# The causal mask of the diagonal block: a select by GpSimd on the exponentials in place of a matmul on the scores

**Trace summary.** One profiled execution on the slowest core, in us unless ns is written; L12 is line 12 of the kernel. 1 busy time (PEld: TensorE's weight loads), 2 busy tenths in 40 slices (PEclk: granted clock), 3 DMA queues, 4 the chain that ended last, 5 costly groups with the idle time before them and its releaser, 6 DMA issues.

```text
span 3535.8 us, 48580 instructions; the slowest of 8 cores (3487.4 to 3535.8 us)
## 1 busy us (share of the span) xinstructions
PE 3464.4 (98%) x19240; PEld 1864.7 (53%) x19240; DVE 1144.8 (32%) x1232; ACT 867.4 (25%) x1119; POOL 299.2 (8%) x432
## 2 busy tenths in 40 slices
PE   6999999999999999999999999999999999999998
PEld 3444444555555555444446666666666666444464
DVE  3256661465565656600102720000000000112126
ACT  2132221466666666600001320000000000000005
POOL 1000000112112111300001100000000000000000
PEclk9999999999999999999999999999999999999999
DMA  9833235122322123244536853333333333424348
GB/s 234 200 124 96 86 124 186 36 48 60 63 58 46 36 51 63 41 79 75 80 57 110 180 115 64 61 72 72 72 71 61 61 72 72 90 51 91 60 90 299
DMA packets 104783, 319.09 MB, mean 90 GB/s; under 512 B 30432, under 2 KB 51808, under 8 KB 83808
## 3 DMA queue, kind: packets, MB, share of 16 engines
q0 software_dynamic: 40896, 194.00, 30.8%
q1 hardware_dynamic: 63648, 121.79, 10.7%
HBM read 461.51 MB, written 48.23 MB: 144 GB/s over the span
## 4 chain that ended last, share of the span: by engine, by line
PE 93%; DMA 5%; DVE 1%; issue 1%; ACT 0%; SPq 0%; POOL 0%; DVEq 0%; ACTq 0%; POOLq 0%
PE pp L721 28%; PE pp L545 14%; PE pp L733 14%; PE pp L632 12%; PE pp L464 6%; PE pp L479 6%; PE pp L595 2%; PE pp L580 2%; PE pp L597 2%; PE pp L578 2%; DMA X2DR<-ytm 2%; PE pp L491 2%; DMA VDR<-vst 1%; DMA xs<-xb 1%; DMA wv<-wvd 0%
## 5 line engine op out<-in xcount | busy, mean ns | idle before, releaser
L721 PE MATMUL pp<-attn,slabs 128*128 128x384 bf16 x6144 | 1000.5, 326 | 0.0
L721 PEld LDWEIGHTS pp<-attn,slabs 128*128 128x128 bf16 x6144 | 600.7, 98 | 395.8
L545 PE MATMUL pp<-xto,wq 128*128 128x384 bf16 x3072 | 559.5, 326 | 0.2 <-ACT q L883 0.2
L632 PE MATMUL pp<-ring,attn 128*128 128x512 bf16 (+1 forms) x2592 | 505.5, 357 | 0.0
L908 ACT ACTIVATE pex<-pp,bsb 128x1024 bf16<-128x1024 f32 (+1 forms) x384 | 411.4, 1075 | 251.5 <-PE pp L580 205.7
L733 PE MATMUL pp<-ring,x 128*128 128x512 bf16 (+1 forms) x2268 | 442.1, 355 | 0.0
L545 PEld LDWEIGHTS pp<-xto,wq 128*128 128x128 bf16 x3072 | 299.1, 98 | 241.7 <-issue 9.6
L632 PEld LDWEIGHTS pp<-ring,attn 128*128 128x128 bf16 x2592 | 253.5, 98 | 240.3 <-issue 2.6
L733 PEld LDWEIGHTS pp<-ring,x 128*128 128x128 bf16 x2268 | 221.9, 98 | 213.9
L1146 DVE TENSOR_TENSOR acc<-acc,pex 128x1024 f32<-128x1024 f32 x232 | 285.0, 1228 | 110.1 <-ACT pex L908 105.7
L1181 DVE SCALAR_TENSOR_TENSOR x<-pp,bsb,silst 128x384 bf16<-128x384 f32 x84 | 51.9, 617 | 785.7 <-PE pp L721 785.7
(11 more groups left out here) (96 smaller groups left out, 2107.6 us busy)
## 6 DMA issues: line engine op xcount, KB each, us to landing
slabs<-wgd POOLq DMA_DIRECT2D x64, 1024.0 KB, 9.6
wq<-wqd POOLq DMA_DIRECT2D x32, 1024.0 KB, 10.0
ring<-wdd POOLq DMA_DIRECT2D x64, 512.0 KB, 7.6
ring<-w3d POOLq DMA_DIRECT2D x64, 512.0 KB, 6.8
xt<-xbt SPq DMA_DIRECT2D x24, 1024.0 KB, 7.8
xs<-xb SPq DMA_DIRECT2D x16, 1024.0 KB, 13.6
yout<-oqr SPq DMA_DIRECT2D x25, 416.0 KB, 5.3
XNO<-xnt SPq DMA_DIRECT2D x9, 1024.0 KB, 10.2
```

The lines of the kernel that those rows point to most:

```text
L545: mm = t.matmul(pp[:, bank, 0:128 * w], wq[:, h, i, :], xto[:, lo:lo + w, 128 * i:128 * (i + 1)], start=(i == 0), stop=(i == IC - 1))
L632: return t.matmul(pp[:, bank, 0:w], attn[:, R.head(i), 128 * p:128 * (p + 1)], M.ring[:, n % NR, w * j:w * (j + 1)], start=(i == 0), stop= ...
L721: mm = t.matmul(pp[:, bank, 0:w], M.slabs[:, slab, i, :], attn[:, i, tok], start=(i == 0), stop=(i == IC - 1))
```

**Timings so far.**

| what | value |
|---|---|
| time, median of 3 (lowest to highest) | 3535.91 us (3533.88 to 3537.2) |
| profiled execution: its time, span of its slowest core | 3537.34 us, 3535.8 us |
| spans of cores 0, 1, 2, 3 | 3535.8, 3488.7, 3503.2, 3530.8 us |
| spans of cores 4, 5, 6, 7 | 3532.2, 3487.4, 3503.1, 3527.3 us |
| granted TensorE clock, mean of a core | 0.993 to 0.997 |
| busy on core 0: PE, DVE, ACT, POOL | 3464.4 (98%), 1144.8 (32%), 867.4 (25%), 299.2 us (8%) |
| PE's share of the chain that ended last | 93% |
| first to last score matmul on core 0 | about 642 to 1490 us |

**Task.**

```python
scores = einsum('bskgd,btkd->bkgst', qh, kh) * scale
scores = where(causal, scores, finfo.min)          # causal = tril(ones(S, S))
probs  = softmax(scores)
attn   = einsum('bkgst,btkd->bskgd', probs, vh).reshape(B, S, 4096) @ w_dense.T
x = x + layernorm(attn)                            # qkv is made from layernorm(x)
x = x + layernorm((silu(x1 + b1) * (x2 + b2)) @ w3.T + b3)   # x1, x2 from layernorm(x) @ w12.T
```

**Change tried.** The mask matmul and its constant go. GpSimd sets the exponentials above the diagonal of the first tile's first half to zero in place, and signals this by a new semaphore; TensorE waits for it before it weighs a unit's first tile, VectorE before it adds it. In GpSimd's program the select of unit u+1 stands behind the weight loads of unit u and ahead of the split of unit u's sum.

```diff
-            if tt == 0:
-                mm = t.matmul(pp[:, b0, :], key(ka), qs, start=True, stop=False, skip_group_check=True)
-                mm = t.matmul(pp[:, b0, :].rearrange("p (h j) -> p h j", h=4), idsb,
-                              shut.unsqueeze(1).to_broadcast([128, 4, 128]), start=False, stop=True,
-                              skip_group_check=True)
-            else:
-                mm = t.matmul(pp[:, b0, :], key(ka), qs, start=True, stop=True, skip_group_check=True)
+            mm = t.matmul(pp[:, b0, :], key(ka), qs, start=True, stop=True, skip_group_check=True)
...
             t.wait_ge(s_exp, n + 1)
+            if tt == 0:
+                t.wait_ge(s_msk, u + 1)
             ka, kb = b - 2 * tt, b - 2 * tt - 1
             mm = t.matmul(pvb, vsl[:, ka, :], ex[:, 0:512], start=(tt == 0), stop=(ka == 0), skip_group_check=True)
...
             if tt == min(1, full - 1) or full == 0:
+                v.wait_ge(s_msk, u + 1)
                 if u >= 2:
                     v.wait_ge(s_hl, 2 * (u - 1))
...
+        def mask(u):
+            n = R.tile0[u]
+            own = M.pex[:, n % R.npex, 0:512].rearrange("p (h j) -> p h j", h=4)
+            g.wait_ge(s_exp, n + 1)
+            g.affine_select(own, own, [[0, 4], [1, 128]], ALU.is_ge, 0.0, base=0,
+                            channel_multiplier=-1).then_inc(s_msk, 1)
+
+        mask(0)
         for u in range(NU):
...
                 load_dense(n_next)
                 n_next += 1
                 room -= 1
+            if u + 1 < NU:
+                mask(u + 1)
             split(u)
```

More of the change, by code:

```diff
@@ L261, in build @@
     w3d = nc.dram_tensor("w3d", [64, 128, 2048], F32, kind="ExternalInput").ap()
-    cons = nc.dram_tensor("cons", [128, 384], BF16, kind="ExternalInput").ap()
+    cons = nc.dram_tensor("cons", [128, 256], BF16, kind="ExternalInput").ap()
     bcst = nc.dram_tensor("bcst", [128, NBC], F32, kind="ExternalInput").ap()
@@ L281, in build @@
     MI = 206 * KB
-    cst = sb("cst", [128, 384], BF16, MI)
-    idsb, onesb, shut = cst[:, 0:128], cst[:, 128:256], cst[:, 256:384]
+    cst = sb("cst", [128, 256], BF16, MI)
+    idsb, onesb = cst[:, 0:128], cst[:, 128:256]
     bsb = sb("bsb", [128, NBC], F32, MI + 768)
@@ L413, in build @@
     s_add, s_hl, s_sum, s_lnr, s_rec = sem("exp_added"), sem("split_done"), sem("sum_done"), sem("ln_sum_done"), sem("recip_done")
+    s_msk = sem("diagonal_masked")
     s_pvc, s_att = sem("pv_copied"), sem("attn_done")
@@ L1603, in stage_inputs @@
     bcst[:, FRAC_COL] = 1.0 / D
-    cons = np.zeros((128, 384), dtype=BF)
+    cons = np.zeros((128, 256), dtype=BF)
     cons[:, 0:128] = np.eye(128, dtype=np.float32).astype(BF)
     cons[:, 128:256] = 1.0
-    at = np.arange(128)
-    cons[:, 256:384] = np.where(at[:, None] <= at[None, :], 0.0, -30000.0).astype(BF)
     shared = dict(wvd=wvd, wkd=out_slabs(wk), wqd=out_slabs(w_qkv[0:D]), wdd=out_chunks(w_dense),
```

**Effect.** About level: a run takes 0.33% less time than it did.

The kernel after the change took 0.9967 of the time before (95% interval 0.9954 to 0.9981): 11.7 us of 3535.9. Its undisturbed runs lie between 3523.96 and 3529.89 us; the median over all ten, 3529.24 us, also counts runs in which one die ran at a lower clock, and the ratio leaves those out. Measured a second time on another chip, the ratio was 0.9957 (0.9932 to 0.9981).

A forecast was written before the change was run, and what follows sets the result against it. TensorE, never idle through most of attention, was taken as the bound on core 0 (3535.8 us): -15 us for 72 matmuls, +6 us coming back, sum -9 us. Predicted 3526 us, range 3518 to 3538.

The forecast's parts named there:

- 72 matmuls of 512 columns at one per 0.21 us: Core 0's attention stage: one mask matmul goes per unit, each worth its 0.21 us interval, saving 15 us.
- The select takes 1.0 us with handing over: GpSimd, between the exponential and the weighing: the added select was estimated at 1.0 us, including handing over.
- About 16 times 0.3 us, 5 us, comes back: Fresh steps on core 0: filling matmuls don't hide the select there, so 5 us of the saving is lost.
- The slack of 0.7 us: Fresh step on core 0: about 0.7 us free between the exponential's end and the weighing, without the sum's two matmuls.
- Some 1 us more in the last units: Last units, where ScalarE sets the pace: the removed matmul gives little, so some 1 us more comes back.
- The cores with 56 units save 12 us; core 0 stays the slowest or ties: Across cores: those with 56 units save 12 us, and core 0, at 3535.8 us before, stays slowest or ties.
- The splits, one select later, are needed only four steps on.: GpSimd's queue: the splits come one select later but are needed only four steps on; GpSimd is busy 38 of 200 us.
- The strongest way to the other side: Select takes 2 us or more, or waits behind a split or load; about 24 fresh first tiles stall 1.3 us: 3545 us.

**Why the prediction was right in the sum and wrong in two of its terms.**

The main cause of the gain is the one predicted: TensorE had no idle time through most of the attention stage of core 0 (from its first score matmul to its first dense matmul), and 72 matmuls of 512 columns at one per 0.21 us left it, 15 us. With the mask left out altogether, matmul and select, that stage fell from 851.9 to 836.4 us, 15.5 us, and the core's mean span by 15.7 us. The forecast of 3526 us (-9.9 us of 3535.9) stands beside a measured -11.7 us, and -15 us in the second measurement, on another chip. But it was reached by a loss of 5 us on core 0 that did not occur, and without another loss, on core 3, that did: the time before was set by core 0 or 4 and the time after mostly by core 3, whose mean span in the first measurement was 3524.4 us, beside core 0's 3517.3. That the sum came so near is in part luck.

**The select takes 1.0 us with handing over** (an estimate from GpSimd's 0.82 and 1.20 us for other operations on 512 columns). Near enough: 758 ns in the mean on core 0, median 637, 845 ns in the mean on core 3, 916 on core 6.

**"About 16 times 0.3 us, 5 us, comes back" at the fresh steps of core 0**, where the weighing comes before the filling matmuls. This failed. The slack of 0.7 us was read off a pair of rows that don't belong together: the exponential that ended at 1053.67 us and the weighing at 1054.78 us. TensorE weighs one tile behind; the weighing at 1054.78 used the exponential of the tile before. These are its rows in the trace of before: start, duration, engine, line.

```profile
1048.97 1.10 ACT L908 ACTIVATE pex<-pp,bsb 128x1024 bf16<-128x1024 f32 x1
...
1049.81 0.38 PE L580 MATMUL pp<-q,ksl 128*128 128x512 bf16 x1
...
1050.40 1.11 ACT L908 ACTIVATE pex<-pp,bsb 128x1024 bf16<-128x1024 f32 x1 [0.33 <-PE pp L580]
...
1053.49 0.38 PE L595 MATMUL pp<-pex,vsl 128*128 128x512 bf16 x1
```

Scores at 1049.81, exponential from 1050.40 to 1051.51. The weighing at 1053.49 is that of the tile before it (its exponential began at 1048.97), so the one at 1054.78 is its own: 3.3 us of slack, not 1.1. The first tile of a unit at such a step after the change, core 0, from its exponential to its weighing:

```profile
686.68 1.11 ACT L905 ACTIVATE pex<-pp,bsb 128x1024 bf16<-128x1024 f32 x1 [1.48 <-DVE acc L1140]
...
687.93 0.63 POOL L1300 TENSOR_SCALAR_AFFINE_SELECT pex<-pex 128x512 bf16<-128x512 bf16 x1 [5.45 <-ACT pex L905]
...
690.20 0.38 PE L575 MATMUL pp<-q,ksl 128*128 128x512 bf16 x1
...
690.42 0.38 PE L592 MATMUL pp<-pex,vsl 128*128 128x512 bf16 x1
```

The exponential ended at 687.79 us and the select at 688.56, and TensorE came for the tile at 690.42, right behind the scores and with no idle time before it. In the whole stage of core 0 TensorE waited 2.5 us for the select in one trace and 3.1 us in another, two and three times.

**"Some 1 us more in the last units".** The place was right, the size too small: against the kernel without any mask the select lengthens core 0's stage by 1.4 to 3.3 us, and in the trace after the change both waits for it lie in the last 21 us of the stage (0.37 and 2.14 us). The same happens on core 3, for which the forecast had no such term: 3.1 us of waits for the select, all in the last 110 us of the stage.

**"The cores with 56 units save 12 us; core 0 stays the slowest or ties".** This failed in its first half. With the mask left out altogether core 3's stage lost 10.3 us; with the select in it lost 5.9 us, and core 6's became 4.5 us longer than before. So of core 3's 12 us 1.7 were missing without any select, and the select took 4.4 more, for the larger part by TensorE's waits for the select itself. Core 3 ended with core 0 or behind it (mean spans of 3526.0 and 3525.7 us in the second measurement, 3527.0 and 3517.1 us in the profiled execution of the first). Had core 3 kept its full 12 us, the end would have been core 0's or core 4's, at most a few us earlier: with no mask at all the kernel took 0.9960 of the time before, beside 0.9967 and 0.9957 with the select, and the intervals overlap.

**"The splits, one select later, are needed only four steps on."** The split is GpSimd's cast and subtraction on a unit's softmax sum, for which TensorE waits before two matmuls. This step failed too, and it is what is behind core 6's loss, the largest, though core 6 does not set the time. It was argued with the steps of core 0, which has eight filling matmuls in most of them. The cores of seven blocks have more tiles and fewer queries, so mostly three fillers and steps of 1.35 to 1.51 us on core 6 where core 0 has 2.16, and there VectorE is the busiest engine after TensorE: 791 of 955 us on core 3, 900 of 1035 us on core 6. TensorE was already waiting for the split 7.7 us on core 3 and 6.2 us on core 6 before the change; after it, 8.8 and 18.3 us.

What makes the split late on core 6 was told apart. The wait for the next unit's exponential that now stands ahead of each split costs nothing: alone, it left 1028.0 us of stage on core 6, as without any mask (1028.1). A select that nobody waits for, on a tile of its own, brings 1037.9 us, and the real one 1039.9 and 1039.2 us. So some 10 of its 11.8 us are the running of the select, and 2 us the waiting for it. And the way is the split: with that idle select TensorE's wait for the split grew by 9.6 us, from 11.2 to 20.8, and the stage by 9.8. With the sum's matmuls placed one tile later the wait was 8.4 us and the stage of core 6 fell to 1029.2 us, select and all. In the trace after the change (core 6) one sees GpSimd and VectorE lengthen each other:

```profile
1320.22 1.11 POOL L1300 TENSOR_SCALAR_AFFINE_SELECT pex<-pex 128x512 bf16<-128x512 bf16 x1 [13.63 <-ACT pex L905]
...
1320.94 0.94 DVE L1148 TENSOR_TENSOR acc<-acc 128x512 f32<-128x512 f32 x1
...
1321.99 1.23 DVE L1135 TENSOR_TENSOR acc<-pex 128x1024 f32<-128x1024 bf16 x1
1322.08 1.60 POOL L1285 CAST shi<-acc 128x512 bf16<-128x512 f32 x1 [0.74 <-DVE acc L1148]
...
1323.83 1.94 POOL L1287 TENSOR_TENSOR slo<-acc,shi 128x512 bf16<-128x512 f32 x1
...
1326.03 0.38 PE L603 MATMUL pp<-shi,cst 128*128 128x512 bf16 x1 [0.45 <-POOL slo L1287]
```

The select takes 1.11 us where it takes 0.63 undisturbed, VectorE's last add of the sum 0.94 instead of 0.69, the cast 1.60 instead of 0.60, the subtraction 1.94 instead of 1.15. On core 6 the subtraction's mean rose from 1559 ns before to 1808 ns, and VectorE's busy time in the stage from 899.8 to 916.3 us. From the kernel that only waits for the exponential to the one whose select nobody waits for, the split ended 0.56 us later in the mean, counted from the start of VectorE's last add of the unit, 0.17 us of it by the cast's later start in the queue and the rest by longer operations. How much of TensorE's waiting each of the two makes stays open: no run has the one without the other.

**The strongest way to the other side**, the select behind a split, at 3545 us. It did not happen, since the change puts the select first. As a danger it was real, but with another place and another price: with the split put ahead of the select the kernel took 3615.39 and 3617.25 us, and TensorE waited for the select in nearly every unit of the cores with seven blocks, while core 0, whose tiles the forecast counted, waited 4.8 us for it (there the order was another in 31 of 72 units). Nor does 3545 come out of its own terms: 3535.9 - 15 + 24 x 1.3 = 3552 us, before the short units.

**What to carry to other kernels.**

A matmul taken from a TensorE that never idles is worth its issue interval, and can be counted ahead; what replaces it must be judged on every core that is near the end, since the one with shorter steps or a busier VectorE may take over as the slowest. Before reading a slack from two rows, follow the tile: in a loop that computes one tile ahead and consumes one behind, the next consumer in the timeline is not that of the exponential just finished. And work moved to GpSimd is not free because GpSimd is idle: the order in its queue decides, and its operations and VectorE's lengthen each other.

**What the runs showed of the hardware.**

GpSimd's operations have no one duration here: on core 6 the cast of 512 columns took 0.60 to 1.69 us, the two-input subtraction 1.15 to 2.18 us, the select 0.63 to 1.63 us. What decides is whether VectorE is in an add on two SBUF inputs when they begin. In the trace of the kernel after, core 6, 36 of the 56 selects began with more than 0.15 us of such an add left, and each ended 0.49 to 0.50 us after that add; the other 20 took 0.63 us. For the cast it was 0.47 us after the add in 19 cases, and 0.60 to 0.61 us otherwise; for the subtraction 1.01 to 1.02 us after it in 43 cases, and 1.15 to 1.16 us otherwise. It works the other way too: the 25 of VectorE's 128x512 adds on two SBUF inputs that began in the middle of an operation of GpSimd ended 0.54 to 0.55 us after it, and the other 55 took 0.69 us. A select that shares no data with the add does it as well: up to 1171 ns, where all 56 took 691 to 694 ns without the select. The Trainium skill, "SBUF — State Buffer", section "SBUF: two separate sides", has VectorE and GpSimd take a shared pair of ports for a whole instruction, against a VectorE operation with two SBUF inputs when GpSimd's reads SBUF, and the one that starts later blocked; these numbers agree, as the later one ends a fixed time after the earlier.

The spread between runs of one core's span is several us (core 0 after: 3517.1 us on one chip, 3528.5 us on another), and so part of a span's change lies outside attention: of core 0's 18.7 us in the first profiled execution the stage explains 12.2, and from the end of the stage to the end of the program the same kernel took 2037.7 us in one trace and 2046.1 us in another. The stage between two events of TensorE repeated within 2 us on core 0 and within 0.4 us on core 3 for the same program. For effects of this size the stage was the better measure.
